# Vision tower tokenizer: a second buffer for the turned half of h and for the squares, and another order of variance and inverse transform on TensorE

### What does this kernel compute?

```python
h = layer_norm(x @ fc0_w + fc0_b, ln0_g, ln0_b)          # 128 images, 64x64 pixels, 32 channels
for i in range(4):
    x_ft = rfft2(h)                                      # 12 x 12 modes of two corners are kept
    out_ft[:, :, :12, :12]  = einsum('bixy,ioxy->boxy', x_ft[:, :, :12, :12], w1)
    out_ft[:, :, -12:, :12] = einsum('bixy,ioxy->boxy', x_ft[:, :, -12:, :12], w2)
    x1 = irfft2(out_ft)
    x2 = einsum('bchw,oc->bohw', h, conv_w[i]) + conv_b[i]
    h = layer_norm(x1 + x2, ln_g[i], ln_b[i])
    if i < 3: h = gelu(h)
h = gelu(h @ fc1_w + fc1_b); h = gelu(h @ fc2_w + fc2_b); h = h @ fc3_w + fc3_b
```

### What does the change do?

The second turned half of h (ip = 1) goes to the first half of `xsq`, which also takes the turned output of the transform along y; the second square (w = 1) goes to `ht`. On TensorE the first variance moves behind the second half of `forward_y` and behind the first part of `mix`, right before the second variance, so that `inverse_x(u + 1, 0)` stands between the halves of `forward_y`. The waits follow the new owners of the buffers.

```diff
     sq = xsq[:, 1].rearrange("p (a n) -> p a n", a=4)
+    sq_two = [sq, ht[:].rearrange("p a b c -> p (a b c)").rearrange("p (a n) -> p a n", a=4)]
+    ht_two = [ht[:], xsq[:, 0].rearrange("p (a b c) -> p a b c", b=2, c=C)]
...
-                               ht[32 * quad:32 * quad + 32, :, yh, 8 * cq:8 * cq + 8].rearrange("p x c -> p c x"),
+                               ht_two[ip][32 * quad:32 * quad + 32, :, yh, 8 * cq:8 * cq + 8]
+                               .rearrange("p x c -> p c x"),
...
-                m = mm(ps[32 * ct:32 * ct + 32, 0, :], ones_w[:, w, :], sq[:, ct, :], start=(w == 0), stop=(w == 1))
+                m = mm(ps[32 * ct:32 * ct + 32, 0, :], ones_w[:, w, :], sq_two[w][:, ct, :], start=(w == 0), stop=(w == 1))
...
                 forward_y(u - 1, 0)
             elif last:
                 hidden(u - 1, 0)
-            if now:
-                variance(u, 0)
             if following:
                 inverse_x(u + 1, 0)
             if turning:
...
                 mix(u, m, 2, 0)
             if now:
+                variance(u, 0)
                 variance(u, 1)
             if following:
                 inverse_x(u + 1, 1)
...
             need(dve, h_done, 2 * u + ip + 1)
-            need(dve, fy_mm, 2 * f + ip)
-            need(dve, m3_mm, 4 * heads(u))
-            v.transpose(ht[:].rearrange("p a b c -> p (a b c)"),
+            need(dve, fy_mm, 2 * f - 1 + ip)
+            if ip == 0:
+                need(dve, m3_mm, 4 * heads(u))
+            else:
+                need(dve, fx_mm, f)
+                need(dve, m2_mm, 2 * NSTEP * heads(u))
+            v.transpose(ht_two[ip].rearrange("p a b c -> p (a b c)"),
                         h[b][:, g, 2 * ip:2 * ip + 2].rearrange("p a w n -> p (a w n)")).then_inc(ht_done, 1)
...
             need(pool, y_cp, 2 * u + 1)
-            need(pool, var_mm, 2 * u)
+            need(pool, var_mm, 2 * u - 1)
...
             need(act, y_cp, 2 * u + w + 1)
-            need(act, var_mm, 2 * u + w)
-            s.activation(sq, h[b][:, g, :, w, :], ACT.Square).then_inc(sq_done, 1)
+            need(act, var_mm, 2 * u)
+            if u and stage(u - 1)[0] < LAYERS:
+                need(act, fy_mm, 2 * forwards(u - 1) + 1)
+            else:
+                need(act, fy_mm, 2 * forwards(u - 1) if u else 0)
+                need(act, m3_mm, 4 * heads(u - 1) if u else 0)
+            s.activation(sq_two[w], h[b][:, g, :, w, :], ACT.Square).then_inc(sq_done, 1)
```

### What does the profiler show before the change?

How to read it: one execution, slowest core, us unless ns; L and a number is a source line. 1 busy time by engine, 2 the same in 40 slices (tenths; PEclk the granted TensorE clock), 3 DMA queues, 4 the chain that set the end, 5 groups by cost and what they waited for, 6 DMA issues and landing times. The chain is left out here.

```text
span 5447.1 us, 197095 instructions
## 1 busy us (share of the span) xinstructions
PE 4383.3 (80%) x92266; PEld 2030.9 (37%) x92266; DVE 3009.9 (55%) x2938; ACT 3198.1 (59%) x2536; POOL 576.2 (11%) x164
## 2 busy tenths in 40 slices
PE   6778777888888888888888888888888888856776
PEld 1334343322344443222444442222444433215555
DVE  6777776223777764225677672227666752245554
ACT  4445455777555557776555568775555668743222
POOL 1111111001111111001111110001111110000000
PEclk8778788998788888998888889987888889967555
DMA  2333333100333332001323331002333320002100
GB/s 48 121 118 105 107 98 106 44 7 13 83 109 95 98 102 76 12 7 36 110 81 96 110 89 55 10 8 78 84 103 101 85 85 29 3 19 83 35 23 16
DMA packets 372350, 366.17 MB, mean 67 GB/s; under 512 B 248942, under 2 KB 307694, under 8 KB 370158
## 3 DMA queue, kind: packets, MB, share of 16 engines
q1 hardware_dynamic: 371566, 353.94, 22.6%
HBM read 246.89 MB, written 106.95 MB: 65 GB/s over the span
## 5 line engine op out<-in xcount | busy, mean ns | idle before, releaser
L836 POOL TENSOR_TENSOR xsq<-h 128x2048 f32<-128x2048 f32 x160 | 576.0, 3600 | 4163.9 <-ACT h L848 4163.9
L848 ACT ACTIVATE h<-ps,cb 128x2048 f32<-128x2048 f32 x320 | 630.8, 1971 | 490.6 <-PE ps L463 449.3
L706 DVE TENSOR_TENSOR h<-ps,h 128x1024 f32<-128x1024 f32 x640 | 738.6, 1217 | 239.2 <-PE ps L483 239.2
L738 DVE STREAM_TRANSPOSE hturn<-h 128x2048 f32<-128x2048 f32 x256 | 590.7, 2307 | 401.5 <-PE ps L522 250.0
L860 ACT ACTIVATE h<-h,bet,gam 128x2048 f32<-128x2048 f32 x320 | 670.7, 2096 | 202.4 <-DVE h L706 202.4
L522 PE MATMUL ps<-hturn,dft_y 32*32 32x256 f32 x16384 | 630.5, 604 | 120.8 <-DVE hturn L738 80.7
L463 PEld LDWEIGHTS ps<-idft_y,zturn 28*64 28x64 f32 x32768 | 543.2, 193 | 378.4 <-issue 378.1
L463 PE MATMUL ps<-idft_y,zturn 28*64 28x64 f32 x32768 | 594.1, 297 | 71.1 <-issue 70.2
L889 ACT ACTIVATE xsq<-ps,b 128x1024 f32<-128x1024 f32 x512 | 541.7, 1109 | 45.1 <-PE ps L584 44.5
L596 PE MATMUL ps<-xsq,f 128*64 128x512 f32 x2048 | 502.3, 612 | 80.5 <-ACT hturn L899 55.7
L483 PE MATMUL ps<-rstd,selb 32*128 32x512 bf16 x1280 | 280.1, 467 | 284.5 <-DVE h L706 261.1
(11 more groups left out here) (152 smaller groups left out, 4231.0 us busy)
## 6 DMA issues: line engine op xcount, KB each, us to landing
mix_w<-scr_w SPq DMA_DIRECT2D x336, 384.0 KB, 4.3
scr_x<-xs SPq DMA_DIRECT2D x128, 288.0 KB, 3.6
xm<-scr_x SPq DMA_DIRECT2D x512, 72.0 KB, 2.2
scr_y<-ym SPq DMA_DIRECT2D x96, 384.0 KB, 5.8
yx<-scr_y SPq DMA_DIRECT2D x512, 72.0 KB
mix_w<-in_l_mix SPq DMA_DIRECT2D x48, 384.0 KB, 4.1
scr_w<-mix_w SPq DMA_DIRECT2D x48, 384.0 KB, 2.6
scr_p<-pos_s SPq DMA_DIRECT2D x8, 1024.0 KB, 3.9
```

Of the source, the lines that this page charges most:

```text
L706: v.tensor_tensor(hv, ps[:, 4 + 2 * (j % 2):6 + 2 * (j % 2), :], hv, ALU.mult).then_inc(z_done, 1)
L738: v.transpose(ht[:].rearrange("p a b c -> p (a b c)"), h[b][:, g, 2 * ip:2 * ip + 2].rearrange("p a w n -> p (a w n)")).then_inc(ht_done, 1)
L836: nc.gpsimd.tensor_tensor(sq, hv, hv, ALU.mult).then_inc(sq_half, 1)
L848: s.activation(h[b][:, g, :, w, :], ps[:, 0:4, :], ACT.Identity, bias=cb[:, k:k + 1]).then_inc(y_cp, 1)
```

### How fast was the old version?

| | us |
|---|---|
| median of 3 runs | 5441.36 (5440.59 to 5455.79) |
| profiled execution, its own time | 5448.84 |
| its span in the trace | 5447.1 |
| TensorE (PE) busy | 4383.3 (80%) |
| VectorE (DVE) busy | 3009.9 (55%) |
| ScalarE (ACT) busy | 3198.1 (59%) |
| GpSimd (POOL) busy | 576.2 (11%) |
| mean granted TensorE clock | 0.831 of full |

### What happened to the run time?

Change in run time: -1.5%.

The changed kernel takes 5360.98 us (median of 4 runs, 5354.92 to 5369.82) beside 5443.62 us of the kernel before: ratio 0.9845, 95% interval 0.9825 to 0.9866. In the profiled executions the span fell from 5447.1 to 5358.1 us, by 89.0 us.

A forecast was written before the change was run, and what follows sets the result against it. TensorE was taken to set the pace, with holes where VectorE's second turn of h waits for a shared buffer. A mean gain of 0.6 us over 128 turning cycles gives 77 us: 5441 - 77 = 5364 us, range 5310 to 5420.

The forecast's parts named there:

- A turning cycle wins 0.6 us, 77 us in all: In the 128 cycles that turn h, a mean gain of 0.6 us each was claimed, 77 us together.
- an undisturbed cycle: The cycle in the profile rows: statistics starting near 1484.1 instead of 1484.77, about 0.7 us won.
- The 0.4 us counted for a cycle at the lower clock: At the lower clock TensorE's work grows, VectorE's 2.31 us turn doesn't, so the hole shrinks: gain 0.4 us.
- TensorE's part takes 8.5 us without a hole: Both y-transform halves, both inverses along x and both variances run without a hole from 1474.28: 8.5 us, to about 1482.9.
- A cycle of layer 0 is worth about the same as another: A layer 0 cycle shows a hole of 0.60 us before the change, claimed to be worth about the same.
- The 32 head cycles stay: The 32 cycles of the hidden layers were claimed to keep their length, with no gain or loss.
- The way to slower, the variance behind a mix whose operands come late (5471 us): In 64 mixing cycles late operands put the first variance's 1.07 us on the path: +68 against 38 won; slower 0.04.
- ScalarE's square stays ahead of its variance: On ScalarE, the square was claimed to start 1 us earlier and stay ahead of the variance using it.

### Why was the prediction right, and which of its terms were not?

The forecast was 5364 us (5310 to 5420), faster with 0.9; measured were 5360.98 us, ratio 0.9845 (0.9825 to 0.9866). The main cause of the gain is the one it named, and it is shown: TensorE paces a cycle, and with one buffer for both halves of the turned h it stood still until VectorE had turned the second half. With the two buffers alone, in the old order, the kernel took 5385.38 us (0.9884 of before, 0.9859 to 0.9908), 58 us less than before. The new order in the cycles that turn h takes another 68 us off (5317.49 us with buffers and order there and the old order in the 32 cycles of the hidden layers, the head cycles), and the new order in the head cycles gives 43.5 us back (5360.98).

That the number came within 3 us is in part luck. The cycles that turn h won 137 us and not 77, the head cycles lost 44 us and not nothing, and the two errors nearly cancelled. (Of the cycles of layers 1 to 4 that turn h, the "mixing" ones also multiply modes with their weights on TensorE, and the "quiet" ones don't.)

- **A turning cycle wins 0.6 us, 77 us in all: too small.** The cycles other than the heads fell from 3234.8 to 3097.7 us, 137.1 us over 128 turning cycles or 1.07 each: 2.1 us in a quiet one of layer 0 (20.73 to 18.61, means), 1.28 in a quiet one of layers 1 to 4 (23.01 to 21.74), and 0.28 in a mixing one. For an undisturbed cycle the prediction had 0.7 us: TensorE done 0.3 us earlier, and VectorE no longer 0.4 us late behind its turn_x. In that cycle, a quiet one of layer 1, VectorE's part came out right (its last turn of z follows TensorE by 0.07 us instead of 0.47) and TensorE's was too small: TensorE is done 8.08 us after the start of the y transform instead of 8.89, 0.8 us earlier, and the statistics start 1.17 us earlier. The 0.4 us counted for a cycle at the lower clock had no row behind it, and no run measured it by itself. The buffers alone give 65.2 us over all those cycles. The other half is the order's: turn_x starts ahead of both variances, and so it is out of the way when the last inverse is done. TensorE's idle time ahead of the forward transform along x, which is a wait for turn_x, fell from 53.5 to 7.9 us; with the buffers alone it stayed at 58.8.
- **TensorE's part takes 8.5 us without a hole: too long.** In a quiet cycle of layer 1 it took 8.08 us (from the start of the first half of the y transform at 1431.05 to the end of the last inverse at 1439.13), because durations were added where starts should have been subtracted. The first variance is recorded with 1.06 us, but the next matmul group starts 0.89 us behind its start; the other groups overlap by 0.07 us each. That is 0.4 of the 0.5 us by which the gain of such a cycle was forecast too small; another 0.1 is a slip, as 8.5 us from 1474.28 come to 1482.8 and not 1482.9. The Trainium skill (TensorE: Matmul & The Clock Gate, Step-by-step: what each phase is for) says that a matmul's drain runs under the fill of the next; the starts in this trace agree with such an overlap, though the ends of matmuls in a profile are modelled.
- **A cycle of layer 0 is worth about the same as another: wrong.** The prediction took the hole of 0.60 us for the whole gain of layer 0. But there TensorE has no inverse along x between the halves of the y transform, and VectorE goes straight from turn_x to the statistics. Ahead of the second half stood the hole and, inside the wait for the turn, a variance that took 1.94 us at the low clock. In one such cycle the second half started 4.84 us after the first and now starts 2.26 us after it; over the quiet cycles of the layer the gain is 2.1 us. The buffers alone take the hole away and leave the variance: they give 0.7 (20.73 to 19.99).
- **The 32 head cycles stay: wrong.** They went from 49.31 to 50.79 us (mean of 30), 44 us in all. The first variance had stood where TensorE would have waited for ScalarE's first gelu; moved behind the second piece of the hidden product, it leaves a hole of 1.32 us and lengthens the path to the second hidden product. With the first variance put back in those cycles alone the kernel took 5317.49 us, and the head cycles 49.44. So the move is the cause, but the holes are the smaller part of the loss: TensorE's idle time there grew by 11.8 us, and the same matmuls took 32.5 us longer, at a mean granted clock of 0.905 beside 0.939. Why less was granted stays open. The move had been costed where it helps and not where the same line of the code runs beside other work.
- **The way to slower, the variance behind a mix whose operands come late (5471 us): didn't come.** TensorE's idle time ahead of the mix fell from 103.2 to 90.2 us by the page, and the 48 mixing cycles as a whole became 13.4 us shorter and not 68 longer. They won far less than the quiet ones, though, and why isn't settled: two executions with the same code in those cycles (the changed kernel, and the one with the old order in the head cycles) gave 1368.5 and 1356.6 us, so 12 us of such a sum are chance and the 13.4 us hardly stand out from it. In some mixing cycles TensorE stands still inside a run of matmuls for a microsecond or two with nothing waited for. No run separated that.
- **ScalarE's square stays ahead of its variance: right, and it hangs on the second buffer.** With one buffer for both squares and all else as changed, TensorE waited 2.09 us for ScalarE's square between the variances, and the kernel took 5816.65 us; with the new order and no new buffer at all it took 6093.28 us (one run each). In the latter TensorE waited 227.0 us in all for turns of h ahead of the y transform, beside 80.7 us in the kernel before. The new order needs both buffers; what either is worth by itself in the old order no run shows.

The prediction said nothing of the mean granted clock. It fell, from 0.831 to 0.817 in the profiled executions (0.813 to 0.817 in four of the changed kernel, 0.829 to 0.837 in seven of the kernel before), though TensorE had fewer holes; so the win isn't the clock's. With the head cycles in the old order it was 0.819 at 5317.49 us.

### What carries over to other kernels?

When a wait behind a shared buffer goes, ask which engine's operation ends last next, and move work on the pacing engine so that the other's long operation starts as early as it can: here that was worth as much as the buffers (68 us beside 58), and without them it cost 12%. Cost a reordered line in every kind of cycle that runs it: a piece of work that lengthens one path may be filling a hole in another, and a move made for 128 cycles took back in the other 32 a third of what there was to gain (43.5 of 126 us). Where TensorE's groups follow each other, subtract starts; added durations count their overlap twice.

### What did the runs show of the hardware?

Where a kernel had more holes in TensorE, it lost more than their length. With the new order and the old buffers, TensorE stood idle 1.74 and 2.10 us in a quiet cycle of layer 2, and a variance of 8 matmuls between these holes took 1.92 us where others took 1.06. That cycle had 2.34 us more idle time than the same one in the kernel before, and 2.48 us more busy time of the same matmuls. Over five cycles of layer 0 the granted clock was 0.59, beside 0.72 in the kernel before:

```profile
1449.41:1577.17 127.76, 94.21 (x1340) 32.15 (x1338) 76.95 (x63) 59.31 (x37) 18.00 (x6) 0.59 0.15 39
```

```profile
1315.19:1420.62 105.43, 84.54 (x1340) 27.68 (x1338) 76.62 (x63) 59.37 (x37) 17.99 (x5) 0.72 0.19 46
```

(The stretch of five cycles with the order alone, then in the kernel before: stretch and length, then busy us and instructions of TensorE, its weight loads, VectorE, ScalarE and GpSimd, granted clock, DMA share, GB/s.) The same 1340 matmuls were busy 94.21 us instead of 84.54. The loss and the lower clock came together here; no run changed one without the other. And fewer holes did not mean a higher clock: the changed kernel's mean is 0.014 lower than that of the kernel before. What is seen is the level in each stretch and not why it was granted.
